# Reordering the prologue of an attention and mixture-of-experts kernel: loads, maxima, gate products and idle products

**Trace summary.** How to read it: one execution, slowest core, us unless ns; L and a number is a source line. 1 busy time by engine, 2 the same in 40 slices (tenths; PEclk the granted TensorE clock), 3 DMA queues, 4 the chain that set the end, 5 groups by cost and what they waited for, 6 DMA issues and landing times.

```text
span 424.4 us, 6048 instructions
## 1 busy us (share of the span) xinstructions
PE 377.8 (89%) x2123; PEld 182.2 (43%) x2123; DVE 273.5 (64%) x649; ACT 228.4 (54%) x425; POOL 92.2 (22%) x123
## 2 busy tenths in 40 slices
PE   7559998899999997998988969999999999787884
PEld 7238443343355342543734323333452443234463
DVE  4537994777985988774268515798858881141373
ACT  2310457545668762533854435776786644578422
POOL 6126041620410079200353000004101800010010
PEclk8858589979999997899999997999999999999999
DMA  8380526503300900170042000000018000001400
GB/s 192 43 91 1 114 38 169 75 3 76 75 2 5 197 5 0 37 165 0 27 52 25 0 1 25 2 2 1 1 47 158 1 2 1 0 26 55 96 2 25
DMA packets 23773, 19.46 MB, mean 46 GB/s; under 512 B 6768, under 2 KB 20496, under 8 KB 23744
## 3 DMA queue, kind: packets, MB, share of 16 engines
q1 hardware_dynamic: 23328, 18.69, 22.5%
q10 hardware_dynamic: 416, 0.39, 0.3%
HBM read 11.22 MB, written 1.17 MB: 29 GB/s over the span
## 4 chain that ended last, share of the span: by engine, by line
PE 64%; DVE 18%; ACT 5%; issue 5%; POOL 4%; DMA 2%; SPq 1%; POOLq 0%; DVEq 0%; ACTq 0%
PE bank L952 60%; DVE mn L837 9%; DMA gate_w<-in_L_ffn_gate_w 2%; ACT pr L687 2%; DVE sl L942 1%; PE bank L1128 1%; POOL xn L564 1%; POOL rstd L555 1%; PE bank L989 1%; ACT L687 1%; DVE xn L764 1%; PE bank L1035 1%; PE bank L1163 1%; DVE q_left L814 1%; DVE stat L869 1%
## 5 line engine op out<-in xcount | busy, mean ns | idle before, releaser
L837 DVE TENSOR_REDUCE mn<-bank 128x1 f32<-128x512 f32 (+3 forms) x304 | 185.9, 656 | 61.9 <-PE bank L952 61.3
L687 ACT ACTIVATE pr<-bank 128x512 f32<-128x512 f32 x288 | 160.8, 600 | 105.9 <-PE bank L952 104.3
L952 PE MATMUL bank<-ka,qa 96*128 96x128 bf16 (+3 forms) x576 | 113.1, 290 | 10.8 <-DVE mn L837 4.6
L952 PE MATMUL bank<-qa,ka 98*128 98x512 bf16 x288 | 111.7, 399 | 4.9 <-DMA qa<-shiftT 2.5
L952 PE MATMUL bank<-pr,va 128*32 128x512 f32 x576 | 81.1, 636 | 0.7 <-ACT pr L687 0.7
L952 PEld LDWEIGHTS bank<-ka,qa 96*128 96x128 bf16 x576 | 49.7, 103 | 60.9 <-DVE mn L837 24.9
L952 PEld LDWEIGHTS bank<-qa,ka 98*128 98x128 bf16 x288 | 28.2, 101 | 87.9 <-ACT pr L687 40.4
L952 PE MATMUL bank<-hT_parts,up_parts 128*128 128x512 f32 (+1 forms) x216 | 61.8, 415 | 1.1 <-ACT sl L691 1.0
L554 POOL TENSOR_SCALAR rstd<-mv 128x4 f32<-128x4 f32 (+2 forms) x9 | 2.1, 235 | 191.6 <-DVE mv L870 178.5
L952 PEld LDWEIGHTS bank<-hT_parts,up_parts 128*128 128x128 f32 x216 | 39.1, 191 | 10.4 <-issue 1.8
L629 POOL TENSOR_TENSOR sl<-sl,comb_wide 128x512 f32<-128x512 f32 x24 | 29.9, 1277 | 61.0 <-ACT sl L691 32.3
(11 more groups left out here) (140 smaller groups left out, 267.9 us busy)
## 6 DMA issues: line engine op xcount, KB each, us to landing
comb_wide<-comb_rows SPq DMA_DIRECT2D x6, 1024.0 KB, 9.7
qa<-q_marks SPq DMA_DIRECT2D x4, 768.0 KB, 5.8
qa<-qp SPq DMA_DIRECT2D x18, 128.0 KB
comb_wide<-comb_rows SPq DMA_DIRECT2D x2, 768.0 KB, 7.9
xs<-in_L_attn_x SPq DMA_DIRECT2D x4, 256.0 KB, 6.5
qa<-qp SPq DMA_DIRECT2D x12, 64.0 KB
out_x<-xs SPq DMA_DIRECT2D x3, 256.0 KB, 2.3
sl<-in_L_ffn_e_win SPq DMA_DIRECT2D x1, 512.0 KB, 3.8
```

The source lines that it names most:

```text
L687: act.activation(pr[:, n % NPB, g, :], s_bank[in_s[x] % NS][:, :], ACT.Exp, scale=SCALE).then_inc(s_read, 1)
L837: v.tensor_reduce(mn[:, place[u] % 2, part, h:h + n], m_bank[k % NM][:, 0:n * w].rearrange("p (n w) -> p n w", w=w), AX.X, ALU.max, negate ...
L952: return pe.matmul(out, lhsT, rhs, start=start, stop=stop, skip_group_check=True)
```

**Starting point.**

| | us |
|---|---|
| median of 3 runs | 426.47 (422.23 to 426.51) |
| profiled execution, its time | 426.12 |
| its span | 424.4 |
| PE, PEld busy | 377.8, 182.2 |
| DVE, ACT, POOL busy | 273.5, 228.4, 92.2 |
| mean granted TensorE clock | 0.936 of full |

**Computes.**

```python
mod = (silu(c) @ wmod).reshape(B, 6, 1, -1)        # shift, scale, gate for attention and for the FFN
sa, ca, ga, sb, cb, gb = mod[:, 0..5]              # ga, gb kept at least 0.25 in size
h = layernorm(x) * (1 + ca) + sa                   # x is (2, 1024, 128)
q, k, v = split(h @ w_attn)                        # 16 heads of 8; ONE shared key and value head
att = softmax(where(causal, q k^T / sqrt(8), -inf))
x = x + ga * ((att v) @ w_proj)
h = layernorm(x) * (1 + cb) + sb
g = sigmoid(h @ gate_w.T)                          # 16 experts, the top 4 kept and normalised
x = x + gb * (shared_ffn(h) + sum over experts of combine * expert_ffn(h))
```

**Patch.** It touches the hand-written part of `plan` and of `side` only. No instruction's operands change.

- `loads` moves from behind c0's `q_send`s, `k` and `v` to ahead of c0's `hT`, so ahead of the sends on SP.
- `marks` of c1 moves from planner time 0.2 (behind the shift DMA of tile 0) to directly behind c0's sends.
- The stats of the third chunk move from planner time 4.0 to directly behind c0's `k_set`; those of the last chunk from 6.0 to 90.0.
- Tile 1's maxima start directly behind c1's `k`, `k_rest` and `k_mid`: three of them, the shift of tile 0, three more, then `v` of c1 and `gates`, then the last two.
- The sixteen `fill` products are gone.
- Four instead of six maxima of tile 2 come before the first scores; `k_set` of c1 moves from ahead of them to planner time 3.0, behind the fourth scores product.

```diff
--- before.py
+++ after.py
@@ -226,11 +226,11 @@
 
     c0, c1 = CHUNKS[0], CHUNKS[1]
     plan += [("stats", c0), ("silu",), ("norm", c0), ("warm", 11), ("cond",), ("warm", 2), ("stats", c1), ("norm", c1)]
-    plan += [("hT", c0), ("warm", 3), ("q", c0), ("q_rest", c0)]
+    plan += [("loads",), ("hT", c0), ("warm", 3), ("q", c0), ("q_rest", c0)]
     plan += [("q_send", c0, n, s0, CH // 2) for s0 in (0, CH // 2) for n in SENDS]
-    plan += [("k", c0), ("k_rest", c0), ("k_mid", c0), ("v", c0), ("k_set", c0)]
-    side += [(4.0, ("stats", CHUNKS[2])), (6.0, ("stats", CHUNKS[3]))]
-    side += [(8.0, ("norm", CHUNKS[2])), (116.0, ("norm", CHUNKS[3])), (0.2, ("marks", c1)), (18.0, ("fetch",)), (28.0, ("w_split", 0)),
+    plan += [("marks", c1), ("k", c0), ("k_rest", c0), ("k_mid", c0), ("v", c0), ("k_set", c0), ("stats", CHUNKS[2])]
+    side += [(90.0, ("stats", CHUNKS[3])), (3.0, ("k_set", c1))]
+    side += [(8.0, ("norm", CHUNKS[2])), (116.0, ("norm", CHUNKS[3])), (18.0, ("fetch",)), (28.0, ("w_split", 0)),
              (31.0, ("w_split", 1)), (34.0, ("w_split", 2)), (44.0, ("marks", CHUNKS[2])), (60.0, ("marks", CHUNKS[3])), (10.0, ("sentinels",))]
 
     def through_shift(u):
@@ -250,18 +250,19 @@
         while st["job"] <= last_job[u]:
             one_max()
 
-    plan += [("loads",), ("hT", c1), ("q", c1), ("q_rest", c1)]
+    plan += [("hT", c1), ("q", c1), ("q_rest", c1)]
     max_of(order[0])
-    plan += [("k", c1), ("k_rest", c1), ("k_mid", c1), ("gates",)]
-    while st["job"] <= last_job[order[1]]:
+    plan += [("k", c1), ("k_rest", c1), ("k_mid", c1)]
+    for j in range(3):
         one_max()
-        plan.append(("fill", 2))
-    plan += [("v", c1)]
     through_shift(order[0])
+    for j in range(3):
+        one_max()
+    plan += [("v", c1), ("gates",)]
+    max_of(order[1])
     side.extend((0.5 + 1.3 * i, ("q_send", c1, n, 0, CH)) for i, n in enumerate(SENDS))
-    for j in range(6):
+    for j in range(4):
         one_max()
-    plan += [("k_set", c1)]
     for n, (u, kt, first, last) in enumerate(blocks):
         if first:
             through_shift(u)
```

**After the run.** Run time went down by 1.1%.

The changed kernel takes 419.12 us at the median of four runs (418.65 to 421.32), beside 426.32 us of the kernel before on the same chip. The ratio is 0.9893 with a 95% interval of 0.9846 to 0.994: faster by 1.1%. (The ratio is worked out from all the runs; the two medians alone lie 7.2 us, 1.7%, apart, which four runs a side can't be trusted for.) The forecast was 421.5, with a range of 417.5 to 427. Two later comparisons of the same kernel gave 0.9882 [0.9839, 0.9925] and 0.9868 [0.9821, 0.9914]. Together they put the gain near 5.1 us; the profiled executions lie further apart, 7.6 us.

A forecast was written before the change was run, and what follows sets the result against it. It took TensorE (PE busy 89%) to pace the kernel's middle, so an earlier start of steady work pays: between leads of 3.6 and 6.1 it took 5.0 off 426.12, 421.1, or 421.5 against the median 426.47; range 417.5 to 427.

The forecast's parts named there:

- The loads and the sends: Prologue: loads issued before the query transfers land at 16.6 to 18.7, `gate_w` near 17.6; delay of sends taken as 0 us.
- Rival A: Prologue: early loads hold up the sends, first maxima 3.6 us later, gain falls to 1.4, time 425; chance 0.12.
- The first scores: End of prologue: new order starts the first scores near 38.0, before 42.71, 4.7 us on TensorE; wrong if before 36 or after 40.
- The two stats: 1.24 us each leave VectorE's 51 to 56 stage; third chunk's hidden behind `k_set`, last chunk's near 160 cost 0, bound 1.24.
- TensorE's 4.7: TensorE's lead in us, from first scores at 38.0 instead of 42.71; the gain of 5.0 was taken next to it.
- VectorE's 6.1: VectorE's lead in us in the scores' stage, grown from 3.6 by the stats leaving it.
- The clock: Without idle products, mostly half clock up to the scores, costing little while VectorE paces (0.63 against 0.69 us).
- Rival C: Dense TensorE from 22.85 to 33 raises the clock: 1.1 us better, up to 2 more in the scores' stage, 418.5; chance 0.13.
- the 1.1 of the prediction: Prologue: `v` and `gates` at full clock instead of half would make both engines' leads 1.1 us better.
- Rival D: Half clock lasts past 51: at 12 us gain gone (426.5), from 22 us 431; chance 0.08 up to 12 us, 0.05 beyond.
- the wait on `gate_w`: Prologue: one DMA holds the chain for 8.25 us, up to 31.18; early loads remove this wait.
- a lead of 5 us at the scores should last to the end: After the prologue: prediction called itself wrong if a 5 us lead at the scores is not one at the end.

The follow-up runs named there:

- the first pair: First profiled executions of the kernel before and the changed kernel, no further edit; spans 7.6 us apart, run medians 426.32 and 419.12 us.
- changed kernel's first and third trace: Changed kernel without further edit, profiled in its first and third comparison with the kernel before: ratios 0.9893 and 0.9868, medians 419.12 and 418.49 us.
- new order, loads as before: Changed kernel with loads, c1's marks and both stats put back where the kernel before had them; ratio to before 0.988.
- small idle products: Changed kernel plus three 128-column bf16 idle products behind each maximum of tiles 2 and 3 up to the first value products; ratio to before 0.9857.
- idle products kept: Changed kernel with the sixteen idle products put back, two behind each maximum of tile 1; ratio to before 0.9882.
- the pair without early half clock: Second profile of the kernel before (span 419.5 us, ratio 0.9999) beside the third of the changed kernel (ratio 0.9868); no further edit in either.
- before, again: Kernel before, unchanged, profiled a second time; ratio 0.9999 over ten runs, span 419.5 us in this trace.
- changed kernel, second trace: Changed kernel, unchanged, run and profiled a second time; ratio to before 0.9882.

**Why the prediction was right.**

The forecast was a gain of 5.0 us; the three comparisons of the changed kernel give 1.07, 1.18 and 1.32%, 4.6 to 5.6 us. The mechanism was right, the first scores being brought forward by a new order in which VectorE sets the pace. That the end came out within 0.6 us of the forecast is in part luck, as the last two paragraphs here show. Step by step:

**The loads and the sends.** Right on both counts. `gate_w` landed at 13.6, earlier than the 17.6 allowed for, since 4.0 us from issue was enough there. The sends were not held up: from the first send's issue to the first maximum it took 9.50, 9.26 and 9.38 us in the changed kernel's traces, 9.83 and 9.57 in those of before. Rival A is out. The rule of the Trainium skill (DMA: Bandwidth & Descriptors, section "Queues, rings and completion order") that an engine consumes descriptors in ring order was hardly put to the test: in the first trace the loads had landed by 13.9, with the first send issued at 13.07, and no run here shows what longer loads would do.

**The first scores.** 37.0 against a forecast of 38.0, within what was said to prove it wrong. 0.3 us of the difference is chance ahead of the first maximum (22.57, not 22.85). The term that was mis-sized is named above: maxima at 0.69 us each should have been 0.61, eight of them 0.6 us. The reading of the earlier trace rows ahead of the sum, one maximum in 1.38 us for all eight, was wrong too, as that pace held for three. No term of the sum hangs on it, since both queues were built anew, but it puts the idle products' cost too high: 2.7 us in all, not the 5.5 that eight times 0.69 would give. The rest of the queue model came out close: `v` 1.82 (taken: 1.8), gates ready 33.64 (34.6), tile 2's sixth maximum done near 38.9 (39.9).

**The two stats.** The third chunk's were covered by VectorE's wait, as said. Taking both out of the next stage was worth at most 0.1 us, so it was right to stay near TensorE's 4.7 and not VectorE's 6.1; the 0.3 us that the forecast added for it is not borne out. The last chunk's came back at about 150 us and found room; VectorE's rows in the changed kernel, beside the earlier trace rows:

```profile
150.93 0.38 DVE L755 BATCH_NORM_AGGREGATE mv<-stat 128x2 f32<-128x6 f32 x4
151.22 0.66 DVE L943 TENSOR_TENSOR sl<-sl,bank 128x512 f32<-128x512 f32 x1
151.79 1.28 DVE L838 TENSOR_REDUCE mn<-bank 128x1 f32<-128x512 f32 x2
153.52 0.69 DVE L943 TENSOR_TENSOR sl<-sl,bank 128x512 f32<-128x512 f32 x1 [0.44 <-PE bank L953]
```

The reductions before and after are in step, there is still an idle 0.44 ahead of 153.52, and the lead in the first pair was 8.21 us at the eighth output (136.29) and 8.20 at the ninth (161.55). Cost: nothing.

**The clock.** Here the prediction was right for a partly wrong reason. It expected half clock up to the scores: so it was, in the changed kernel's first and third trace. It called the clock a matter of what TensorE does; the traces show that the same instructions are granted different clocks in different executions. The times of one kernel spread by more than the gain, 420.66 to 426.84; how much of that is the clock is shown for one stretch alone, the 3 us above. Rival C's mechanism (full clock early) occurred in one trace of the changed kernel (28.4 to 31.8) and gave 0.3 us from maximum to scores, as the clock fell when `v` began. Where it fell on `v` (27.2 to 30.6, new order with loads as before), the stretch was 1.15 us shorter than in the first trace, which is the 1.1 of the prediction. Rival D did not occur: the clock came back at 49.3, 52.3 and 48.2 us. The rule of the Trainium skill (TensorE: Matmul & The Clock Gate, section "Part 1: The HAM clock gate (the "warmup" mystery)") that activity releases the clock agrees with the small idle products, with which it came up at 42.0 instead of 52.3 in the trace beside it; that it speaks against taking out the old ones is not borne out by the time, since kept in the new order they gained nothing. By itself it doesn't account for 37.00 to 49.20 either, where TensorE was busy for 12.20 of 12.20 us and the clock stayed at half.

**What carried the gain.** From first maximum to first scores, before: 19.55 to 19.86 us. Loads alone take 0.8 to 1.1 off, no idle products alone 3.0 to 3.3, and the new order without idle products 6.3 to 6.6 without moving the loads, of which some 1.1 is the full clock during `v` in that trace. These don't add up to the changed kernel's 5.1 to 5.8, since the new order takes in both: with it, early loads and no idle products gain nothing that shows ("new order, loads as before", "idle products kept"). No run has the order alone, with loads and idle products both as before. The prediction had listed the wait on `gate_w` first, as the chain does; it is the smallest part.

**From the scores on.** The lead shrank between the first scores (5.38 us in the pair without early half clock) and the third output (5.01), where two more maxima now stand behind the scores (that they are the cause is argued), and to 3.5 us in that pair's spans. By the sign in the prediction, that a lead of 5 us at the scores should last to the end, this pair speaks against it; that the runs give 5.1 us all the same rests on executions that no trace shows, and the second trace of before, at 421.24 us, is one of its fastest. For 0.5 us of the loss the trace has a cause, in the last section. Another 0.5 us between 165 and 176 us lies where each trace has a half-clock stretch, beginning 3.3 us apart while the work is 4.5 us apart; that this is the cause is argued, not shown. The last 0.4 us go behind 340 us and stay open.

**What to carry to other kernels.**

The chain of waits says who came last, not what removing it saves: read what else stood between that point and the goal, here a pace of 1.38 us per maximum that two idle products per maximum set for as long as the clock was at half. When the work of two engines meets at three banks, put long single-engine jobs (`v`, the gates) behind a filled queue; that, not the early loads, was the gain (putting them apart as well made the prologue shorter, but in the time that is not shown). And where the clock of one execution is chance, compare traces from an event behind the disturbed part, and never take the difference of two profiled spans for the effect.

**What the runs showed of the hardware.**

**A small copy waits for GpSimd.** VectorE's cast of 16 columns from f32 to bf16 takes 0.17 to 0.18 us where GpSimd rests (25.72 in the changed kernel's first trace). In the rows below it takes 0.89 and 0.37 us, each time ending 0.03 us behind a GpSimd operation on SBUF. First VectorE, then GpSimd, in the changed kernel's third trace; then the same pair in "before, again":

```profile
76.32 0.89 DVE L851 CAST shift<-mn 128x16 bf16<-128x16 f32 x1
```

```profile
74.83 2.35 POOL L521 TENSOR_TENSOR up_parts<-sl,up_parts 128x1024 fp32r<-128x1024 f32 x1
```

```profile
81.33 0.37 DVE L850 CAST shift<-mn 128x16 bf16<-128x16 f32 x1
```

```profile
79.31 2.36 POOL L520 TENSOR_TENSOR up_parts<-sl,up_parts 128x1024 fp32r<-128x1024 f32 x1
```

74.83 plus 2.35 is 77.18, and the cast ends at 77.21; 79.31 plus 2.36 is 81.67, and it ends at 81.70. In this pair the changed kernel comes to the cast earlier in GpSimd's operation and waits 0.52 us longer, which is the 0.5 us of lead lost between the third and the fourth output. It is no fixed cost of the change: all thirteen traces have this meeting, with 0.37 to 2.29 us for the cast, and in the first pair it was 0.88 before and 0.83 after. In its prologue the same happens at 35.55 (0.42 us, GpSimd's first gate operation running from 34.41 to 35.94): 0.25 us that the new place of the gates costs. The reductions out of PSUM hardly slowed beside such operations (seven in 4.43 us at 71.86, 0.63 each). The Trainium skill has the two engines' SBUF interfaces shared (GPSIMD Engine Reference, section "1. Specifications"), with contention for some forms of VectorE's instructions; these rows agree, with 0.2 to 2.1 us more for the cast. Not every meeting costs that. A cast inside a GpSimd operation on 128x4 elements took its usual 0.17 us, three times in each of the thirteen traces (and beside GpSimd's scaling of 128x128 tiles it took 0.28 to 0.34), as here in the first trace of before:

```profile
151.59 1.04 POOL L555 TENSOR_TENSOR rstd<-rstd,neg_half 128x4 f32<-128x4 f32 x1
```

```profile
152.00 0.17 DVE L850 CAST shift<-mn 128x16 bf16<-128x16 f32 x1
```

**The column of the granted clock can read full where the products take half-clock times.** 2.69 us for twelve conditioning instructions stood under 1.00 (changed kernel, second trace), as 1.47 did in other traces. The factor between them is 1.83, that between the value products at half and full clock; that it was the clock is inferred from this.
